# Issuing a group's mean-of-squares products ahead of its last two output tiles

**Trace summary.** How to read it: one execution, slowest core, us unless ns; L and a number is a source line. 1 busy time by engine, 2 the same in 40 slices (tenths; PEclk the granted TensorE clock), 3 DMA queues, 4 the chain that set the end, 5 groups by cost and what they waited for, 6 DMA issues and landing times.

```text
span 442.4 us, 18049 instructions
## 1 busy us (share of the span) xinstructions
PE 351.0 (79%) x7328; PEld 285.1 (64%) x7328; DVE 396.4 (90%) x579; ACT 263.6 (60%) x650; POOL 113.8 (26%) x157
## 2 busy tenths in 40 slices
PE   1786898465979888898798887988989889677793
PEld 1575766453767767676676775776767767574583
DVE  8889888239999999999999999999999999949595
ACT  1777265226666666666666666666666666612991
POOL 7536544380020210202202012021120210024573
PEclk9989699869999999999999999999999999988998
DMA  7005148720321313213223132131321401300002
GB/s 214 1 1 192 47 167 293 236 59 19 75 65 37 83 41 73 73 24 86 57 46 78 19 92 60 35 82 32 76 66 28 89 6 30 73 18 2 0 26 71
DMA packets 60182, 30.67 MB, mean 69 GB/s; under 512 B 36880, under 2 KB 58928, under 8 KB 60016
## 3 DMA queue, kind: packets, MB, share of 16 engines
q1 hardware_dynamic: 59376, 29.22, 25.4%
q10 hardware_dynamic: 576, 0.73, 0.6%
q0 software_dynamic: 192, 0.18, 0.2%
HBM read 19.11 MB, written 11.01 MB: 68 GB/s over the span
## 4 chain that ended last, share of the span: by engine, by line
DVE 60%; issue 17%; PE 8%; ACT 6%; POOL 3%; SPq 2%; DMA 2%; DVEq 1%; POOLq 0%; ACTq 0%
DVE pT L894 30%; DVE negmax L886 20%; PE pair L1012 2%; DVE xh L702 2%; ACT v_rep L602 1%; ACT v_rep L590 1%; PE pair L969 1%; DVE x L828 1%; DMA qs_scratch<-pT 1%; POOL grs L472 1%; DVE stat L692 1%; DVE sqsum L814 1%; DMA stage_k<-kc_scratch 1%; PE pair L1181 1%; SPq L309 1%
## 5 line engine op out<-in xcount | busy, mean ns | idle before, releaser
L633 ACT ACTIVATE probs<-pair,negmax 128x512 f32<-128x512 f32 x256 | 173.7, 683 | 113.5 <-DVE negmax L886 113.5
L886 DVE TENSOR_REDUCE negmax<-pair 128x2 f32<-128x1024 f32 x128 | 150.7, 1178 | 12.4 <-PE pair L1131 12.3
L1114 PE MATMUL pair<-stage_k,stage_c 128*32 128x512 f16 x1024 | 116.3, 404 | 51.5 <-ACT probs L633 41.7
L894 DVE STREAM_TRANSPOSE pT<-probs 128x1024 f32<-128x1024 f32 x128 | 155.7, 1216 | 0.6 <-ACT probs L633 0.6
L1120 PE MATMUL pair<-stage_z,stage_q 128*32 128x512 f16 x1024 | 110.6, 381 | 0.0
L1131 PE MATMUL pair<-stage_z,stage_q 128*32 128x318 f16 (+59 forms) x1024 | 102.3, 280 | 0.0
L508 POOL COPY v_diag<-v_rep 32x512 f32 (+1 forms) x64 | 38.9, 607 | 233.0 <-PE pair L1146 225.6
L1114 PEld LDWEIGHTS pair<-stage_k,stage_c 128*32 128x32 f16 x1024 | 49.8, 140 | 73.9 <-ACT probs L633 56.6
L1126 PE MATMUL pair<-stage_z,stage_q 128*32 128x216 f16 (+56 forms) x1024 | 97.3, 275 | 0.0
L1146 PE MATMUL pair<-pT,v_diag 128*32 128x128 f32 (+1 forms) x2176 | 93.4, 272 | 3.6 <-DVE pT L894 3.6
L1146 PEld LDWEIGHTS pair<-pT,v_diag 128*32 128x32 f32 x2176 | 73.6, 115 | 4.1 <-DVE pT L894 3.8
(11 more groups left out here) (112 smaller groups left out, 322.4 us busy)
## 6 DMA issues: line engine op xcount, KB each, us to landing
stage_z<-z_scratch SPq DMA_DIRECT2D x16, 254.0 KB
qs_scratch<-pT SPq DMA_DIRECT2D x12, 256.0 KB, 3.0
stage_q<-qs_scratch SPq DMA_DIRECT2D x126, 24.0 KB
stage_z<-z_scratch SPq DMA_DIRECT2D x16, 128.0 KB
qc_scratch<-pT SPq DMA_DIRECT2D x8, 256.0 KB, 3.4
kc_scratch<-pT SPq DMA_DIRECT2D x8, 256.0 KB, 3.9
stage_k<-kc_scratch SPq DMA_DIRECT2D x16, 128.0 KB
stage_z<-z_scratch SPq DMA_DIRECT2D x16, 127.5 KB
```

Source lines behind the costliest of these rows:

```text
L633: nc.scalar.activation(probs[:, q % 6, :], score_pair(q // 2)[:, q % 2, :], ACT.Exp, bias=negmax[:, q % 8:q % 8 + 1], accum_out=rowsum[:, ...
L886: nc.vector.tensor_reduce(negmax[:, 2 * n % 8:2 * n % 8 + 2], score_pair(n)[:, :, :], AX.X, ALU.max, negate=True).then_inc(max_ready, 1)
L894: nc.vector.transpose(pT[:, par, 2 * n:2 * n + 2, :].rearrange("p a s -> p (a s)"), probs[:, 2 * n % 6:2 * n % 6 + 2, :].rearrange("p a s ...
L1114: mm(bank[32 * j:32 * j + 32, :], all_rows[:, 32 * j:32 * j + 32], stage_k[:, par, :], start=True, stop=False, skip_group_check=True)
```

**Old kernel.**

| | us |
|---|---|
| median of 3 runs | 444.58 |
| lowest, highest | 442.99, 445.47 |
| the profiled execution's own time | 444.58 |
| its span | 442.4 |
| TensorE matmul busy | 351.0 (79%) |
| VectorE busy | 396.4 (90%) |
| ScalarE busy | 263.6 (60%) |
| GpSimd busy | 113.8 (26%) |

**Computes.**

```python
x = x + 0.5 * ffn(layernorm(x))       # x is 4 x 512 x 128, float32
x = x + attention(layernorm(x))       # 16 heads of 8, relative positions
x = x + 0.5 * ffn(layernorm(x))

def ffn(x):
    h = layer_norm(x, ln1_g, ln1_b)
    h = gelu(einsum('bsd,hd->bsh', h, ternary_quant(w1)) + b1)   # hidden 512
    h = layer_norm(h, ln2_g, ln2_b)   # mean and variance over the 512
    return einsum('bsh,dh->bsd', h, ternary_quant(w2)) + b2
```

**Patch.**

`mean_squares` of the first three groups is issued one step earlier, behind the hidden products of steps 7, 11 and 15 and ahead of the tiles of those steps (the third tile of the group). That of the last group stays where it was, behind the last tile.

```diff
                         mm(ps[n % 2], w1T[:, k], xT_high[:, tokens], start=True, stop=False)
                         mm(ps[n % 2], w1T[:, k], xT_low[:, tokens], start=False, stop=True).then_inc(s["hid"], 1)
+                    if n % 4 == 3 and 7 <= n < 4 * B + 3:
+                        mean_squares(s, (n - 7) // 4)
                     t = n - 5
                     if 0 <= t < NT:
                         g = t // 4
...
                             ins = mm(out_tile(t), ge[:, (4 * g + c) % 8, k], w2c[:, c, :],
                                      start=(c == 0), stop=(c == HC - 1))
                         ins.then_inc(s["ffn"], 1)
-                    if n % 4 == 0 and n >= 8 and n < 4 * B + 8:
-                        mean_squares(s, (n - 8) // 4)
+                    if n == 4 * B + 4:
+                        mean_squares(s, B - 1)
```

**Forecast.** The prediction took TensorE and ScalarE to run almost in step in the two FFN stages, ScalarE waiting for TensorE's tiles. It summed 444.6 + 1.1 (last stage) + 0.5 (first stage) = 446.2 us, range 444.0 to 448.2.

**Outcome.** New time over old: 1.0056, so slower.

| | before, us | after, us |
|---|---|---|
| median, 11 runs each | 443.78 | 446.59 |
| lowest, highest | 442.45, 445.68 | 445.24, 449.27 |
| span of the profiled execution | 442.4 | 445.3 |

The ratio is 1.0056, with a 95% interval of 1.0030 to 1.0083: the kernel became slower by about 2.5 us.

The account below looks back on a forecast made before the run.

Parts of the forecast that it names:

- No work is added, and what ended behind the tiles ends in front of them: Both FFN stages: eight tiny products of three groups, about 0.3 us together, move ahead of the group's last two output tiles.
- The GELU of the last stage slips by about 1.5 us: Last FFN stage, second group: tile ends near 427.9 us instead of 426.3, so the GELU of 426.40 begins 1.5 us later.
- Slack takes back some 0.4 and I keep +1.1: Last FFN stage: slack between the queues takes back some 0.4 us of the GELU's slip, leaving +1.1 us at the end.
- First stage, +0.5 us through GpSimd's subtraction and the reciprocal root behind it: First FFN stage, first group: GELU slips 1.7 us, subtraction ends near 36.9 us, reciprocal root of 36.33 follows: +0.5 us.
- Nothing comes back, since the statistics need the group's last tile too: VectorE's statistics also need the group's last tile, which now ends later, so the earlier products gain no time.
- The clear slowdown at 447.8 us, both GELU slips passed whole to the end: Both FFN stages: GELU slips of 1.5 and 1.7 us pass whole to the end; slower by over 0.5% had chance 0.38.

**Why the prediction was right, and where its sum was not.**

The forecast was a small loss, 446.2 us with a range of 444.0 to 448.2, from a baseline of 444.6. The kernel took 446.59 us against 443.78, a ratio of 1.0056 (1.0030 to 1.0083). The direction and the wait held. The expected rise was 1.6 us and the measured one about 2.5, and one term of the sum was clearly too small. That 446.2 lies so near to 446.59 is in part luck: the median that the forecast started from was 0.8 us above the later one. The class given the best chance, a change within 0.5% (0.57), missed by a hair at 0.56%, and the interval of the measurement lies on both sides of 0.5%.

**The cause.** TensorE runs its instructions in order. The early products wait for VectorE's split of the summed squares, and two output tiles and a hidden product that wait for nothing of the kind now stand behind them. ScalarE's thirteenth GELU may not overwrite its buffer before the second of these tiles has been read. With the whole order kept and only the wait taken away, by letting the products read weights that are ready, the kernel took 443.92 us against 443.90 (ratio 0.9997, 0.9972 to 1.0022). With the second group of the last stage alone issued early, at the true wait, it took 445.21 against 443.90 (1.0037, 1.0011 to 1.0063). That one wait, about 1.2 us long and 1.6 us dear, is the main cause of the outcome.

**"No work is added, and what ended behind the tiles ends in front of them": right.** The kernel without the wait ran as fast as before.

**The GELU of the last stage slips by about 1.5 us: right.** Against the stage's first GELU it came 1.65 us later (18.82 us behind it before, 20.47 after).

**"Slack takes back some 0.4 and I keep +1.1": this step failed.** The slack was there. Behind the late GELU, VectorE waited 0.86 us for a square, and its last sum of squares of the third group slipped by 1.04 us where the GELU had slipped by 1.64. But the forecast let that slip run to the end unchanged, and it grew. The late cast behind the sum now ran beside GpSimd's addition of a constant to x and took 1.39 us for 0.43, so its end slipped by 2.00 us. The distance from the second group's mean to the last group's grew from 8.72 to 10.49 us, so the term was 1.77. Of it 1.59 came with the second group's wait alone. By an estimate from these rows, with the cast at 0.43 us the second group's update of x, which stands behind the cast and slipped by 1.72, would have slipped by about 0.8; no run removes the overlap by itself, so how the 1.77 divide between the wait and the cast is an estimate and not shown. The cast took 1.39 us in all three kernels with that wait and 0.43 in the five without. Timed by itself, the last stage's change cost 0.39% (0.10 to 0.67), 1.7 us.

**First stage, +0.5 us through GpSimd's subtraction and the reciprocal root behind it: right in its chain, not settled in its size.** With only the first group early there, the GELU that waits for the fourth tile slipped by 1.90 us against the split, for the 1.7 expected. Yet the update of x slipped by 0.17 us only: GpSimd had sat idle for 1.20 us ahead of the root before, and the subtraction, which no longer ran over VectorE's bias sums, took 1.16 us instead of the 1.70 that the forecast carried over. That was at full clock. In the profiled execution of the whole change the clock fell to half behind the 2.42 us wait, two tiles took 2.07 and 1.93 us, and against the split the update slipped by 2.49 us. But the profiled kernel before has stretches at half clock in this stage as well, from 24 to 27 and from 45 to 50 us, so the fall isn't shown to be a cost of the change. The stage alone timed at +0.23% (−0.04 to +0.50), about 1.0 us, so what it costs on average is not told apart from zero.

**"Nothing comes back, since the statistics need the group's last tile too": right.** The mean of a group is read after its fourth tile, and before the change the products ended 0.2 us behind that tile, and VectorE waited for them once, in the third group of the first stage, for 1.6 us. After it VectorE waited for the tile instead, 0.76 us there and 0.50 us in the first group, and in the profiled execution no group's mean came earlier than before.

**The clear slowdown at 447.8 us, both GELU slips passed whole to the end: it did not come.** In the last stage 1.64 us at the GELU became 1.86 at the last mean, so as much as the whole slip did arrive, though by way of the longer cast. In the first stage 0.17 of 1.90 us reached the update of x at full clock, and 2.49 of 4.09 in the execution with the half clock.

**What to carry to other kernels.**

On an engine with an in-order queue, moving an instruction ahead moves its wait ahead too. Before doing so, read when its input is ready and put it behind everything independent that can run until then; a small instruction that waits 1 us holds back by 1 us whatever stands behind it on its engine. Then look one ring further: the price was set here by the reuse of a buffer on another engine, which waited for the tile behind the wait, and a wait of 1.34 us elsewhere in the same stage cost next to nothing. And look at what the late instructions will run beside: half way down this chain a cast of 0.43 us became one of 1.39. Distances between two events of the last stage came out equal to 0.02 us in kernels that agree there, where whole times spread over 5 us, so a change worth less than 1% is best read that way.

**What the runs showed of the hardware.**

The granted clock after the same idle stretch is not the same from one execution to the next. After 2.42 us without work the clock was 0.50 (half of 2.4 GHz) for about six microseconds in one execution, and after 2.44 us at the same place it stayed at 1.0 in another. In the kernel before it was 0.50 from 24 to 27 us, after TensorE had idled for 2.21 us, and from 45 to 50 us, at the end of an idle stretch of 3.42 us and behind it. The Trainium skill, in "TensorE: Matmul & The Clock Gate", Part 1, says that the gate follows how busy TensorE has been recently and that its monitor does not start with the kernel, so that the moment of a transition differs between runs; these executions agree with that. Filling the idle time with ten products could not be shown to prevent the fall, because it did not come without them either.

A one-column sum on VectorE took 1.11 us while a GpSimd operation of 1.70 us ran, and ended 0.02 us after it; with the GpSimd operation elsewhere it took 0.16 us. The Trainium skill, in "SBUF — State Buffer", section "SBUF: two separate sides", states that the two engines share a port pair that one holds for a whole instruction, with VectorE operations on two SBUF inputs among those that need it while GpSimd reads SBUF. The trace agrees, for this sum has two SBUF inputs. A late GpSimd operation can so shorten a VectorE chain.

The reverse is dearer. A cast of 128x512 on VectorE that started 0.19 us into a GpSimd addition of 128x512 (1.29 us) took 1.39 us and ended 0.29 us after it. In the traces of the eight kernels, all 21 casts of this kind that started during such an addition took 1.37 to 1.39 us, and the 43 others took 0.43 us, also beside GpSimd's operations on 128x4.

What stays open is the first stage's average cost, how often the clock falls behind its wait, and what the last stage would lose with its cast out of GpSimd's way.
